# Context keys and values of all batches computed once in the filling passes and kept in DRAM

## The diff under test

Keys and values of the context for all batches and both layers are computed in 28 steps (2 layers x 2 groups of 8 batches x 7 pieces), interleaved with the head of the first batch and with the first pass of stage A (`FILL`, letter x). ScalarE evicts each piece into buffers of stages that don't yet run, and sends it to DRAM. The head of a cross stage then holds no product of the context: its block-diagonal keys and its values come by 14 transfers a batch and stream from DRAM, into buffers whose zeros are written once at the start. The orders of the passes are new on every engine, and the third and fourth quarter of the weights are loaded in the other order.

```diff
-_CROSS = {"ctx_in": 64, "kv_ps": 2, "ck": 1, "kbd": 2, "vmain": 1, "vtail": 1, "q_ps": 1, "qT": 1, "s_ps": NUNIT,
+_CROSS = {"kbd_in0": 64, "kbd_in1": 64, "v_in": 96, "q_ps": 1, "qT": 1, "s_ps": NUNIT,
...
+        kT_dram = nc.dram_tensor("keys_of_context", [2, KD, P, B * SC], F32).ap()
+        cv_dram = nc.dram_tensor("values_of_context", [2, B * SC, D], F32).ap()
...
-            "C": (("h", [P, TB, D]), ("hT", [P, KD, S]), ("qT", [P, KD, S]), ("crep", [P, KD, P + TAIL]), ("ck", [P, KD, SC]),
+            "C": (("h", [P, TB, D]), ("hT", [P, KD, S]), ("qT", [P, KD, S]), 
...
+        ctx_all = [flat(t, name)[:, 0:KD * GK].rearrange("p (k c) -> p k c", k=KD) for t, name in ((tL, "at"), (tC1, "s"))]
+        key_homes = [flat(tL, name)[:, 0:GK] for name in ("rotA", "rotB", "phi", "qp")]
+        value_homes = [flat(tL, "k2")[:, 0:512], flat(tL, "k2")[:, 512:1024], flat(tL, "rotA")[:, 768:1024],
+                       flat(tL, "phiqT")[:, 0:512], flat(tC1, "h")[:, 0:512], flat(tL, "rotB")[:, 768:1024]]
+        all_banks = [tL["ps"][:, 0], tL["ps"][:, 1], tC1["ps"][:, 0], tC1["ps"][:, 1]]
+
+        KV_STEPS = [(i, g, kind) for i in range(2) for g in range(2) for kind in range(7)]
+
+        def kv_home(g, kind):
+
+            if kind < 4:
+                home = key_homes[2 * g + kind // 2]
+                return home[:, kind % 2 * 308:(kind % 2 + 1) * 308]
+            return value_homes[3 * g + kind - 4]
+
+        def blocks_of(kind):
+
+            return ((0, 1), (2, 3), (4,))[kind - 4]
+
+        def rows_in(block):
+
+            return min(P, GK - block * P)
...
+            if isinstance(it, int) and it in FILL:
+                programs["x"] = context
             for name, turn in zip(STREAMS, "abcd"):
                 for head in (False, True):
                     n = it - LAG[name] + 1 if head else it - LAG[name]
                     if not isinstance(it, int) or 0 <= n < B:
                         programs[turn.upper() if head else turn] = stages[name](n, head)
-            for turn in ORDER[engine]:
+            for turn in (FILL[it] if isinstance(it, int) and it in FILL else ORDER)[engine]:
                 if turn in programs:
                     next(programs[turn])
-            for program in programs.values():
-                assert next(program, "end") == "end", (engine, it)
-
-        def iterate(eng, engine, stages):
+            for turn, program in programs.items():
+                if turn != "x" or it == max(FILL):
+                    assert next(program, "end") == "end", (engine, it, turn)
...
+            def load_all(g):
+
+                for k in range(KD):
+                    sp.dma_start(ctx_all[g][:, k].rearrange("p (b s) -> p b s", s=SC),
+                                 a["ctxT"][g * GB:(g + 1) * GB, :, k, :].rearrange("b p s -> p b s")).then_inc(all_in, 16)
+
             sp.dma_start(tab[:, :], a["tables"]).then_inc(consts_in, 16)
-            for q in range(4):
+            load_all(0)
+            for q in (0, 1, 3, 2):
...
-            def load_ctx(t, batch):
-                for lo, n_c in ((0, SC), (SC, P - SC)):
-                    sp.dma_start(t["crep"][:, :, lo:lo + n_c], a["ctxT"][bass.ds(batch, 1), :, :, 0:n_c]
-                                 .rearrange("o p k s -> (o p) k s")).then_inc(t["sem"]["ctx_in"], 16)
-                for k in range(KD):
-                    sp.dma_start(t["crep"][:, k, P:P + TAIL].rearrange("p (r s) -> p r s", r=NP4),
-                                 a["ctxT"][bass.ds(batch, 1), :, k, P - SC:SC].rearrange("o p s -> (o p) s").unsqueeze(1)
-                                 .broadcast_to([P, NP4, REST])).then_inc(t["sem"]["ctx_in"], 16)
+            def load_ctx(t, i, batch):
+                sems = t["sem"]
+                for g in range(2):
+                    for h in range(HG):
+                        rows = slice(g * 64 + h * DH, g * 64 + (h + 1) * DH)
+                        sp.dma_start(t["kbd"][rows, :, h, :],
+                                     kT_dram[i, :, rows, bass.ds(batch * SC, SC)].rearrange("k d s -> d k s")) \
+                          .then_inc(sems[f"kbd_in{g}"], 16)
+                heads = cv_dram[i].rearrange("c (r h d) -> c r h d", h=2, d=DH)
+                sp.dma_start(t["vmain"][0:SC, :, 0, 0:DH], heads[bass.ds(batch * SC, SC), :, 0]).then_inc(sems["v_in"], 16)
+                sp.dma_start(t["vmain"][SC:P, :, 1, 0:DH], heads[bass.ds(batch * SC, P - SC), :, 1]).then_inc(sems["v_in"], 16)
+                halves = cv_dram[i].rearrange("c (f r h d) -> c f r h d", f=KD, h=2, d=DH)
+                for r in range(NP4):
+                    sp.dma_start(t["vtail"][r * REST:(r + 1) * REST, :, r, 0:DH],
+                                 halves[bass.ds(batch * SC + (P - SC), REST), :, r, 1]).then_inc(sems["v_in"], 16)
 
             sp.wait_ge(init_pool, N_POOL)
             for lo, hi in ((0, RADIUS), (RADIUS + S, SPAD)):
                 sp.dma_start(v_dram[lo:hi, :], tA["vw"][0:hi - lo, 0, 0:D]).then_inc(pads_out, 16)
-            for t in (tC0, tC1):
-                load_ctx(t, 0)
+            sp.wait_ge(init_dve, N_DVE_INIT)
+            load_all(1)
...
-                        if not isinstance(n, int) or n + 1 < B:
-                            after(sp, t, "kv_ps", n, 2)
-                            load_ctx(t, n + 1)
+                        if first(n):
+                            sp.wait_ge(all_out[i], 16 * KV_OUTS)
+                        after(sp, t, "o_ps", n, 0)
+                        load_ctx(t, i, n)
...
+            for t in (tC0, tC1):
+                for name in ("kbd", "vmain", "vtail"):
+                    pool.memset(flat(t, name), 0.0).then_inc(init_pool, 1)
             pool.wait_ge(consts_in, 16 * N_CONST_IN)
+            pool.wait_ge(init_pool, 11)
...
-                        after(pool, t, "ck", n, 1)
-                        for half in range(KD):
-                            pool.tensor_tensor(t["kbd"][:, half], t["ck"][:, half].unsqueeze(1).broadcast_to([P, HG, SC]),
-                                               table("hm4").unsqueeze(2).broadcast_to([P, HG, SC]), ALU.mult) \
-                                .then_inc(s["kbd"], 1)
-                        yield
...
-                        after(act, t, "kv_ps", n, 1)
-                        for half in range(KD):
-                            last = act.activation(t["ck"][:, half], t["ps"][:, 1, half * SC:(half + 1) * SC], ACT.Identity,
-                                                  bias=cols[:, 2 * i + 1, half:half + 1])
-                        last.then_inc(s["ck"], 1)
-                        yield
-                        after(act, t, "kv_ps", n, 2)
-                        for h in range(2):
-                            last = act.activation(t["vmain"][:, :, h, 0:DH],
-                                                  t["ps"][:, 0, 0:D].rearrange("p (r h d) -> p r h d", h=2, d=DH)[:, :, h], ACT.Copy,
-                                                  scale=table("pair_main")[:, h:h + 1])
-                        last.then_inc(s["vmain"], 1)
-                        yield
...
+            def context():
+
+                for at, (i, g, kind) in enumerate(KV_STEPS):
+                    bank = all_banks[at % 4]
+                    home = kv_home(g, kind)
+                    if i and g == 0 and kind == 0:
+                        act.wait_ge(all_out[0], 16 * KV_OUTS)
+                    act.wait_ge(all_ps, at + 1)
+                    if kind < 4:
+                        half, part = kind // 2, kind % 2
+                        act.activation(home, bank[:, 0:308], ACT.Identity, bias=cols[:, 2 * i + 1, half:half + 1]).then_inc(all_sb, 1)
+                        act.wait_ge(all_sb, at + 1)
+                        at_key = g * GK + part * 308
+                        act.dma_start(kT_dram[i, half, :, at_key:at_key + 308], home).then_inc(all_out[i], 16)
+                    else:
+                        blocks = blocks_of(kind)
+                        rows, cols_of = rows_in(blocks[-1]), len(blocks) * D
+                        act.activation(home[0:rows, 0:cols_of], bank[0:rows, 0:cols_of], ACT.Copy).then_inc(all_sb, 1)
+                        act.wait_ge(all_sb, at + 1)
+                        key = g * GK + blocks[0] * P
+                        act.dma_start(cv_dram[i, key:key + len(blocks) * rows, :].rearrange("(b p) d -> p b d", p=rows),
+                                      home[0:rows, 0:cols_of].rearrange("p (b d) -> p b d", d=D)).then_inc(all_out[i], 16)
+                    yield
...
-                        after(pe, t, "ctx_in", n, 64)
+                            if i == 1:
+                                pe.wait_ge(all_sb, len(KV_STEPS))
                         after(pe, t, ("x_out", "pos")[i], n, 0)
-                        for half in range(KD):
-                            for k in range(KD):
```

(157 more changed lines are left out.)

## The computation

```python
x = x + _L0_attn_ref(_layernorm(x), ...)                       # stage A: windowed attention
x = x + _L0_xattn_ref(_layernorm(x), ctx_1024, ctx_1024, ...)  # stage C0
x = x + _L0_ffn_ref(_layernorm(x), ...)                        # stage C0, its end
x = x + _L1_attn_ref(_layernorm(x), ...)                       # stage L: linear attention
x = x + _L1_xattn_ref(_layernorm(x), ctx_1024, ctx_1024, ...)  # stage C1
x = x + _L1_ffn_ref(_layernorm(x), ...)                        # two of eight experts a row

# cross-attention, either layer (16 heads of 16)
qp = q @ Wq + bq
kp = k @ Wk + bk          # k = v = context, 77 rows a batch
vp = v @ Wv + bv
scores = einsum('bhqd,bhkd->bhqk', qh, kh) / sqrt(hd)   # masked
x = einsum('bhqk,bhkd->bhqd', softmax(scores), vh)
return merge_heads(x) @ Wo + bo
```

## The kernel as it stood

| | us |
|---|---|
| median of 3 runs | 1956.32 |
| lowest, highest | 1948.24, 1966.58 |
| profiled execution, own time | 1956.34 |
| its span in the trace | 1954.5 |

### Profiler output for the unedited kernel

How to read it: one execution, slowest core, us unless ns; L and a number is a source line. 1 busy time by engine, 2 the same in 40 slices (tenths; PEclk the granted TensorE clock), 3 DMA queues, 4 the chain that set the end, 5 groups by cost and what they waited for, 6 DMA issues and landing times. The chain is left out here.

```text
span 1954.5 us, 32647 instructions
## 1 busy us (share of the span) xinstructions
PE 1669.5 (85%) x10232; PEld 1276.8 (65%) x10233; DVE 1029.7 (53%) x2922; ACT 790.9 (40%) x1890; POOL 588.4 (30%) x908
## 2 busy tenths in 40 slices
PE   2679989999999999999999999877519999999995
PEld 2567778787787787777877877655305555555553
DVE  2256668667676675676766866653222323232321
ACT  1324635636446356364463563431102232323231
POOL 2121342432423414424234244132022222222221
PEclk9778999989999898998998999877559999999997
DMA  4010111111111111111111111000063222222224
GB/s 132 18 18 14 29 33 20 36 34 18 26 29 28 31 18 36 35 18 26 29 28 31 18 35 27 7 16 17 6 264 76 41 41 41 41 41 40 41 40 105
DMA packets 187408, 77.27 MB, mean 40 GB/s; under 512 B 151025, under 2 KB 181953, under 8 KB 185569
## 3 DMA queue, kind: packets, MB, share of 16 engines
q1 hardware_dynamic: 163120, 47.91, 10.7%
q0 software_dynamic: 13872, 19.16, 5.8%
q10 hardware_dynamic: 10368, 9.59, 1.9%
HBM read 49.06 MB, written 31.75 MB: 41 GB/s over the span
## 5 line engine op out<-in xcount | busy, mean ns | idle before, releaser
L1387 PE MATMUL gu<-w,hT 128*128 x576 | 268.0, 609 | 31.8 <-ACT hT L1423 31.5
L1387 PEld LDWEIGHTS gu<-w,hT 128*128 128x128 f32 x576 | 104.4, 191 | 153.0 <-issue 153.0
L1514 DVE SCALAR_TENSOR_TENSOR gated<-th,gu 128x512 f32<-128x512 f32 x72 | 49.5, 687 | 281.6 <-ACT th L1433 281.6
L395 POOL TENSOR_TENSOR s_C<-s_C,small_C 128x616 f32<-128x616 f32 x64 | 77.9, 1217 | 393.8 <-DVE small_C L1055 393.8
L760 PE MATMUL ps<-vmain_C,pT_C 128*128 128x34 f32 x1024 | 136.7, 280 | 14.9 <-ACT pT_C L533 13.1
L760 PEld LDWEIGHTS ps<-vmain_C,pT_C 128*128 128x128 f32 x1024 | 132.2, 201 | 23.9 <-ACT pT_C L533 23.1
L1398 PEld LDWEIGHTS psY<-w,innerT 128*128 128x128 f32 x576 | 109.6, 190 | 45.9 <-issue 34.9
L1398 PE MATMUL psY<-w,innerT 128*128 x576 | 136.2, 380 | 0.8 <-ACT innerT L1430 0.8
L525 ACT ACTIVATE s_C<-s_C 128x512 f32<-128x512 f32 x128 | 82.1, 642 | 111.4 <-DVE s_C L1059 66.8
L1353 POOL DMA_INDIRECT sum_scratch<-y,to x72 | 112.1, 1558 | 34.4 <-issue 34.4
L1438 ACT ACTIVATE y<-psY,gate 128x256 f32<-128x256 f32 x72 | 34.1, 473 | 215.9 <-PE psY L1398 215.9
(11 more groups left out here) (257 smaller groups left out, 3794.7 us busy)
## 6 DMA issues: line engine op xcount, KB each, us to landing
hin<-sorted_rows ACTq DMA_DIRECT2D x72, 130.0 KB, 2.1
w<-in_w SPq DMA_DIRECT2D x8, 1024.0 KB, 7.1
vw_A<-v_scratch SPq DMA_DIRECT2D x256, 22.0 KB, 2.1
w<-in_proj SPq DMA_DIRECT2D x4, 1024.0 KB, 8.7
x_A<-in_x SPq DMA_DIRECT2D x16, 256.0 KB, 2.9
v_scratch<-v_A SPq DMA_DIRECT2D x16, 256.0 KB, 2.1
sum_scratch<-x_out_C SPq DMA_DIRECT2D x16, 256.0 KB, 2.2
w<-in_w SPq DMA_DIRECT2D x8, 512.0 KB, 8.2
```

The source lines that it names most:

```text
L395: pool.tensor_tensor(t["s"][:, u % 2], t["s"][:, u % 2], mx.unsqueeze(2).broadcast_to([P, HH, SC]), ALU.subtract).then_inc(s["shift_p"], 1)
L1387: last = pe.matmul(gu[:, q, g], hT[:, q, k], w13[:, bass.ds(e, 1), k, g * FF:(g + 1) * FF].rearrange("p o n -> p (o n)"), start=(k == 0), ...
```

## A guess before measuring

The prediction took TensorE to set the pace of steady passes: 1956 us less 54 for removed products plus 27 for the filling gave 1929, and a little clock won back 1926 us, range 1895 to 1960.

## Timing with the edit

Slower: a run takes 0.66% more time than it did.

| | before | after |
|---|---|---|
| median, us (16 runs each) | 1960.17 | 1973.90 |
| lowest to highest, us | 1948.24 to 1970.45 | 1970.07 to 1978.28 |
| profiled execution, span, us | 1954.5 | 1976.5 |
| TensorE products, busy us | 1669.5 | 1647.6 |
| mean granted clock of TensorE | 0.918 | 0.907 |

The ratio is 1.0066, interval 1.0046 to 1.0086: slower by 0.7%, where 1926 us was predicted. The two profiled executions lie 22 us apart, further than the medians (13.7 us): the one of before took 1956.3 us, 4 us under its median, the one of after 1978.3 us, 4 us above. Differences between the two traces come out a little larger than those of the medians.

The account below looks back on a forecast made before the run.

Parts of the forecast that it names:

- TensorE sets the pace of a steady pass: Steady passes: TensorE is busy for 471 of 500 us, other engines far below; some 4.6 of about 79 us idle.
- Of 4.4 us a pass 3.4 us are won, 54 us in all: Cross stages' context products removed from TensorE, 2.2 us per stage, 70 us in all; 3.4 us per pass won over 16.
- this danger: Turn of a pass: without the products filling the wait for normalised rows, TensorE's 2.08 us idle could grow by as much.
- A little of the low clock may be won back: TensorE's granted clock, 0.95 on average: the new order may win back a little, taking the sum from 1929 to 1926 us.
- The filling costs 27 us: 28 steps in the filling passes: 37 us of products, 13 us absorbed before 80 us, 3 us for fills and bytes.
- The small transfers land early enough: Per-batch loads, 14 transfers a stream: some 8 us of queue per stream and pass, early enough before the scores.
- The way to slower: Turn idle grows by the whole 4.4 us, nothing won per pass, ScalarE-paced filling costs 35 us: 1991 us; slower 0.13.

## Afterwards

### Why the prediction was wrong

The main cause: at the turn of each pass, where one pass ends and the next begins, the pace was set not by TensorE's work but by a chain through GpSimd, and the removed products had stood in TensorE's wait for it. With them gone TensorE mostly waited longer: of 4.4 us of products a pass only 0.5 us were won, 3 to 5 us over all the layers behind the second pass, and against that stood 26 us of new work in the filling of the pipeline. That made the kernel 13.7 us slower (1973.9 against 1960.2 us). With as many useless products put back into that wait the kernel took 1947 us: not the 70 us more that 4.4 us in 16 passes would cost, but 27 us less than the changed kernel's 1974.

1. *TensorE sets the pace of a steady pass.* True for most of a pass, where it is busy nearly without a break, and wrong at the turn, where the change acts. The share of busy time (94%) is an average over both. The prediction saw the wait there, 2.08 us, but took the 4.4 us of products beside it as work on the path.

2. *Of 4.4 us a pass 3.4 us are won, 54 us in all.* This is the step that failed. A pass went from 78.04 to 77.52 us, 0.5 us, and eleven of them gave 5.7 us; TensorE's idle time in a pass grew from 5.0 to 8.3 us, and some 0.6 us more went to products at the lower clock. The prediction had named this danger and priced it at 1 us a pass, with the argument that the chain would shorten once GpSimd's masks were gone. It did shorten, by 1.1 us (from 11.76 to 10.65 us between TensorE's routing counts and the transposes of the next batch), and the rest of the pass grew by 0.6 us. What the prediction never followed is what else stood in the chain: GpSimd issues four scatters of the sorted rows, 5 us, ahead of the reciprocal deviation that the normalisation waits for. VectorE had the variance at 764.2 us; GpSimd began at 766.0. With the scatters moved behind the deviations, and nothing else, the kernel took 1938.6 us, 35 us under the changed kernel and 1.3% under the kernel before (ratio 0.9872, 0.9833 to 0.9911). The same move in the kernel before was not run, so what the change itself is worth beside it stays open.

3. *A little of the low clock may be won back.* The other way round: the time at 1.2 GHz grew from 6.8 to 8.4 us a pass. The query projection of the next batch took 3.78 us behind a wait of 4.41 us, and 1.99 us where products filled the wait. The cost of the fall is measured: with the chain unchanged (10.56 against 10.65 us) and the wait filled, a pass was 1.9 us shorter. The kernel before paid this too: with 2.2 us more of useless products in its own wait of 2.08 us it took 1945.6 us instead of 1960.2. The page "TensorE: Matmul & The Clock Gate" of the Trainium skill says in "What's actually happening" that "the default state is throttled, and activity releases the throttle"; this case's traces agree, with products at half speed (3.78 against 1.89 us) behind the wait and none there without it.

4. *The filling costs 27 us.* Right in size: 25.7 us at the second pass. The three terms behind it (37 us of products, 13 us of them absorbed, 3 us for more fills and bytes) were not each confirmed. The products took 39.6 us of TensorE; the first transposes came 2.05 us later (30.39 instead of 28.34 us); that 13 us are absorbed no run shows by itself. That the filling had to cost this is another matter: with the 28 steps moved into waits (before the first rows are there, and during the first softmax) and none between stage A's own projections and scores, the kernel took 1960.4 us, 14 us less. Halving the products instead gave only 3 to 6 us, for TensorE then waited for ScalarE's evictions and its clock fell to 0.76 from 40 to 80 us. So the cost is the delay of the first batch's chain, more than the sum of the work; how it divides between the steps' products, their evictions and the clock was not separated further.

5. *The small transfers land early enough.* Right: with 3 instead of 14 of them a stream and batch the time was 1975.9 us and the pass the same 77.52 us.

6. *The way to slower.* The prediction's strongest one was that all of 4.4 us turns idle, and that the filling costs 35 us with ScalarE pacing it: 1991 us. It had the right mechanism in the passes, where 3.3 us turned idle and 0.5 us were won. The filling cost 26 us, and that ScalarE paces it is not shown. It deserved the greater chance.

The sum by the traces, read at SyncE's store of stage A's values in each pass: +25.7 us until the second pass, +1.0 to the fifth, -5.7 over the next eleven, +1.3 over the rest of the layers, and -0.2 in the experts' part: 22 us of span. The medians of 16 runs each differ by 13.7 us.

### What to carry to other kernels

Before work on the busiest engine is priced as a gain, look at what that engine waits for next: work that stands ahead of a wait is cover, and is worth only what the chain behind the wait shortens. Follow that chain through every in-order queue on it (here GpSimd, where scatters that nobody awaited at the turn stood ahead of five small instructions that TensorE did), for moving one item there may be worth more than the whole change: here 35 us for one move, where the change itself had lost 14. And work moved to the filling of a pipeline is cheap only where it falls into a wait: between the first batch's own pieces it delays all that follows.

### What was not expected of the hardware

- Useless products made both kernels faster: 4.4 us of them in a wait of 4.41 us took 27 us off 1974 us, and 2.2 us in a wait of 2.08 us took 14.6 us off 1960 us. Without them, the waits of 2.08 and 4.41 us are followed by some 7 to 10 us of products at half speed (a granted clock of 0.50, 1.2 GHz). The Trainium skill, in "HAM oscillation — how this bites in real kernels" on the same page of TensorE, tells of this for waits on transfers; here the wait is for another engine's arithmetic, and the trace shows the same.
- The granted clock and the duration of the products tell the same: it was 1.00 from 760 to 768 us and 0.50 from 769 to 775 us, where the products are slow, and it fell while TensorE was idle, in the wait of 4.41 us that ended at 769.05.
- A scatter of 128 rows held GpSimd for 0.96 to 1.11 us and the next could start 0.3 us later, 5.0 us for four, in which nothing else of GpSimd's ran. The page "DMA: Bandwidth & Descriptors" of the Trainium skill says in "SWDGE vs HWDGE vs iDMA" that for such a transfer a core of GpSimd itself computes the descriptors; the trace agrees in that the deviation began only when the fourth issue had ended (766.00 us).
